# Layer 0 attention by pairs of heads, with packed values, in a four-stage transformer kernel

## The chip, the core and the metric

The kernel runs on one core of one Trainium2 chip. The metric is the device time in microseconds of one execution. The engines are TensorE (PE, its weight loads PEld), VectorE (DVE), ScalarE (ACT), GpSimd (POOL) and the engine that issues most transfers (SP).

## The reference

Eight sequences of 256 tokens with 256 features pass four stages, each added to its input through a tanh gate. Only the first is touched by the change:

```
xn = layernorm(x);  q, k, v = xn@Wq+bq, ctx@Wk+bk, ctx@Wv+bv   # 16 heads of 16
scores = q @ k.T / 4          # per head, 256 x 256, blocks of 64 keys:
scores = where(key < end of the query's block of 64, scores, -1e9)
x = x + tanh(g) * (softmax(scores) @ v @ Wo + bo)
# then: mixture of experts (8 experts, top 2), attention with 16 heads of 64, a second mixture
```

## The kernel before

The program has three phases, one after the other. Phase A does layer 0's attention and the routing of the first mixture, phase B the experts, phase C the rest. Phase A takes about the first 310 us.

Phase A loops over eight batches (one sequence of 256 tokens each). Batches 0, 1 and 7 are unrolled, 2 to 6 are one hardware loop, and two steps "8" and "9" drain what is left. Within a batch the order of each engine is written out by hand and the engines meet through semaphores. A batch has 16 slots s, and four groups g of four heads (g = s // 4):

- PE computes the scores of a group (L912 to L926): four heads at a time in four row groups of the array, 32x64 tiles, into the four banks S_BANK. It waits (L918) until ACT has taken all the scores of the group before, since there is one set of score banks.
- DVE reduces the maxima of a group (L718, L719): two instructions for each two heads.
- ACT takes the exponentials (L512): two instructions a head, each followed by a read of the accumulated sum.
- PE transposes the probabilities of the group before (`turn`, L899 to L910): three 128x128 transposes a head into one of two banks T_BANK. ACT copies heads 0 and 1 of the group to pT (L530), DVE heads 2 and 3 (L732).
- PE multiplies them with the values (`values`, L928 to L952) two groups after the scores: four heads in four column tiles of 32 partitions, of which 16 hold results. ACT copies this to oT (L537). There are four such results a batch, so oT has four parts.
- The jobs in the lists PE_A and DVE_A (L72 to L76) lie between: the projections xT, qk0, qk1, v of this and the next batch, in the same bank as the values (O_BANK); and for the batch before, in bank 7, the inverse sums rT, their broadcasts bc0 and bc1 (DVE scales oT to oTn, L632), the output projection wo0 and wo1 (L859, four products of 128x128 by 128x256 each, half of whose rows are zero), the router rt and the ranks (two batches back).
- DVE does the expert's rows xs (L601), the choices (L612 to L616, L654) and the positions (L673 to L680). POOL normalises, takes roots (L405 to L410), the skip (L416, L419) and the scatter of xs (L425). SP loads the next context after v (L325), behind 12 MB of expert weights (L319, L320).

In a batch the ACT order is: copies of pT, copy of oT after `values`, then the exponentials.

## Time and profile before

| | us |
|---|---|
| median of 3 runs (1207.01 to 1208.88) | 1208.43 |
| profiled execution, its own time | 1205.96 |
| its span, first to last instruction | 1204.2 |
| PE busy | 1048.7 |
| DVE busy | 693.6 |
| ACT busy | 500.3 |
| POOL busy | 196.6 |
| mean granted TensorE clock | 0.95 |

The span is cut by the profile in 40 slices of 30 us; phase A is the first ten. Busy times of PE are those of pipelined instructions, whose modelled ends overlap; what one costs beside others is the distance from its start to the next start.

### The profile page before, as it was taken

Reading aid. Unit: us, or ns where it says so; the run is one execution under the profiler, and the core shown is the slowest. Engines: PE = TensorE matmul, PEld = TensorE weight load, DVE = VectorE, ACT = ScalarE, POOL = GpSimd, SP = SyncE. Lnnn points to the kernel's source line nnn. Section 1 sums busy time; section 2 is a strip of 40 time slices with the busy share of each in tenths; the row PEclk is TensorE's granted clock in tenths of the full one; section 3 lists DMA queues with packets and bytes.
Section 4 is the critical chain, followed back from the end, with each engine's and each line's share of the span. In section 5 each row is a group of like instructions: output and inputs, shape, how many; then the busy total and the mean of one; then the engine's idle time right before and its main releaser. Section 6 shows DMA issues by size and latency. Waiting matters only on the chain. (4 is left out here: it accounts for less than half of the span.)

```text
span 1204.2 us, 23723 instructions
## 1 busy us (share of the span) xinstructions
PE 1048.7 (87%) x7658; PEld 794.2 (66%) x7659; DVE 693.6 (58%) x1596; ACT 500.3 (42%) x1665; POOL 196.6 (16%) x252
## 2 busy tenths in 40 slices
PE   2588888886299999995689999999999999999987
PEld 2466666664156666663577788787887878878765
DVE  3456676764322222223577677776867778676653
ACT  1577667762022222223354453444434344353312
POOL 4304443434200000003240101101001110000000
PEclk9899899987599999998799999999999999999998
DMA  8800000000311111112400000101001010000000
GB/s 260 291 10 28 26 19 21 26 15 35 132 50 46 44 44 48 44 48 78 154 25 4 27 1 1 36 0 35 0 0 35 0 35 0 8 2 1 10 9 10
DMA packets 38866, 49.84 MB, mean 41 GB/s; under 512 B 6528, under 2 KB 33536, under 8 KB 38816
## 3 DMA queue, kind: packets, MB, share of 16 engines
q1 hardware_dynamic: 34352, 40.28, 10.1%
q0 software_dynamic: 3120, 8.52, 2.2%
q10 hardware_dynamic: 1344, 0.40, 0.2%
q8 instruction: 29, 0.48, 0.2%
q14 instruction: 21, 0.17, 0.0%
HBM read 36.60 MB, written 12.58 MB: 41 GB/s over the span
## 5 line engine op out<-in xcount | busy, mean ns | idle before, releaser
L1448 ACT ACTIVATE prob<-heads_bank,nmax 128x256 f32<-128x256 f32 x256 | 119.8, 476 | 142.2 <-DVE nmax L1692 142.2
L1128 PE MATMUL heads_bank<-w_up,xgT 128*128 x236 | 110.6, 606 | 0.8 <-ACT xgT L1074 0.8
L1101 DVE TENSOR_TENSOR hh<-heads_bank,sg 128x512 f32<-128x512 f32 x39 | 27.0, 692 | 141.0 <-ACT sg L1080 141.0
L512 ACT ACTIVATE prob<-heads_bank,nmax 128x128 f32<-128x128 f32 (+1 forms) x256 | 104.2, 433 | 9.4 <-DVE nmax L719 9.4
L1698 DVE COPY wv<-heads_bank 128x512 f32<-128x512 f32 x128 | 87.6, 685 | 10.3 <-PE heads_bank L1837 9.4
L1692 DVE TENSOR_REDUCE nmax<-heads_bank 128x2 f32<-128x512 f32 x128 | 82.0, 682 | 17.8 <-PE heads_bank L1848 16.5
L1837 PE MATMUL heads_bank<-ident,prob 128*128 128x128 f32 x512 | 84.5, 288 | 2.3 <-DVE wv L1698 2.3
L1837 PEld LDWEIGHTS heads_bank<-ident,prob 128*128 128x128 f32 x512 | 54.0, 141 | 36.5 <-issue 20.4
L1128 PEld LDWEIGHTS heads_bank<-w_up,xgT 128*128 128x128 f32 x236 | 44.4, 195 | 49.7 <-issue 49.7
L1140 PE MATMUL bank<-w_dn,hT 128*128 x312 | 73.9, 380 | 0.9 <-DVE hT L1108 0.9
L1861 PE MATMUL heads_bank<-wv,V 128*64 128x256 f32 x512 | 70.3, 396 | 0.0
L1423 ACT ACTIVATE pre<-pre 128x256 f32<-128x256 f32 x64 | 26.7, 418 | 95.8 <-DVEq L1648 95.8
L1311 POOL TENSOR_SCALAR lnw<-mv 128x2 f32<-128x2 f32 x16 | 3.6, 223 | 377.0 <-DVE mv L1490 220.3
L1603 DVE TENSOR_TENSOR qk_lo<-bank,qk_hi 128x512 fp32r<-128x512 f32 x64 | 44.2, 691 | 30.5 <-ACT qk_hi L1406 29.4
L1140 PEld LDWEIGHTS bank<-w_dn,hT 128*128 128x128 f32 x312 | 56.3, 190 | 7.6 <-issue 1.6
L1819 PE MATMUL bank<-wd,hT 128*128 128x256 f32 x256 | 59.0, 385 | 2.4 <-DVE hT L1582 2.4
L1794 PE MATMUL bank<-wo,wk 128*128 128x256 f32 x256 | 58.0, 379 | 0.6 <-DVE xp L1622 0.6
L512 ACT ACTIVATION_READ_ACCUMULATOR prob<-heads_bank,nmax 128x1 f32 x256 | 55.9, 218 | 0.0
L1819 PEld LDWEIGHTS bank<-wd,hT 128*128 128x128 f32 x256 | 48.4, 193 | 9.0 <-issue 2.8
L718 DVE TENSOR_REDUCE nmax<-heads_bank 128x2 f32<-128x256 f32 x64 | 26.9, 420 | 46.5 <-PE heads_bank L924 45.9
L1794 PEld LDWEIGHTS bank<-wo,wk 128*128 128x128 f32 x256 | 47.5, 190 | 6.9 <-DVE xp L1622 1.0
L1448 ACT ACTIVATION_READ_ACCUMULATOR prob<-heads_bank,nmax 128x1 f32 x256 | 52.0, 203 | 0.0
(300 smaller groups left out, 2716.5 us busy)
## 6 DMA issues: line engine op xcount, KB each, us to landing
w_up<-w_upT SPq DMA_DIRECT2D x8, 1024.0 KB, 14.1
xg<-rows_in SPq DMA_DIRECT2D x39, 128.0 KB, 2.0
rows_out<-yy SPq DMA_DIRECT2D x39, 128.0 KB, 1.7
w_dn<-w_downT SPq DMA_DIRECT2D x8, 512.0 KB, 12.2
cT<-ctxT SPq DMA_DIRECT2D x8, 256.0 KB, 2.8
cT_raw<-ctxT SPq DMA_DIRECT2D x8, 256.0 KB, 2.7
out<-ob SPq DMA_DIRECT2D x8, 256.0 KB, 2.1
x_all<-x SPq DMA_DIRECT2D x1, 1792.0 KB, 12.7
```

The costliest lines, as they stand in the source:

```text
L512: return act.activation(prob[:, s % NPT, c0:c1], S_BANK[s % G0][:, c0:c1], ACT.Exp, bias=nmax[:, s // G0 % 2, t, s % G0:s % G0 + 1], accum ...
L1101: dve.tensor_tensor(hh[:, u, :], U_BANK[u][:], sg[:, u, :], ALU.mult).then_inc(h_ready, 1)
L1128: ins = pe.matmul(o[:], xgT[:, u, c * P:c * P + P], w_up[:, bass.ds(e * (DC * 2 * HID) + (c * 2 * HID + half * HID), HID)], start=c == 0, ...
L1140: ins = pe.matmul(Y_BANK[:, 0:D], hT[:, u, c * P:c * P + P], w_dn[:, bass.ds(e * (HC * D) + c * D, D)], start=c == 0, stop=c == HC - 1)
L1448: ins = act.activation(prob[:, s % 4, t * S:t * S + S], S_BANK[s % 2][:, t * S:t * S + S], ACT.Exp, bias=nmax[:, s % 4, t:t + 1], accum_ou ...
L1603: dve.tensor_tensor(qk[1][:, p % 2, :], r[:], qk[0][:, p % 2, :].bitcast(F32), ALU.subtract).then_inc(taken, 1)
L1692: dve.tensor_reduce(nmax[:, (s + h) % 4, :], S_BANK[h][:].rearrange("p (t k) -> p t k", t=TT), AX.X, ALU.max, negate=True).then_inc(nmax_r ...
L1698: dve.tensor_copy(pT[:, (s - 2) % NPT1, :], T_BANK[:]).then_inc(pT_taken, 1)
L1794: ins = mm(r[:, 0:D], oTn[:, g, t * P:t * P + P], wo[:, g, :], start=g == 0, stop=g == NP1 - 1)
L1819: ins = mm(r[:, 0:D], hT[:, c, t * P:t * P + P], wd[:, c, :], start=c == 0, stop=c == FC - 1)
L1837: ins = pe.transpose(o[:, kt * S + t * P:kt * S + t * P + P], p[:, t * S + kt * P:t * S + kt * P + P], ident[:])
L1861: ins = mm(O_BANK[HD1 * j:HD1 * j + HD1, 0:S], V[:, g // 2 % 2, kt, g % 2 * P + HD1 * j:g % 2 * P + HD1 * j + HD1], pT[:, (2 * g + j) % NP ...
```

## The change

Everything lies in phase A.

- A batch has eight slots p, one for each pair of heads, and the score banks make two sets: pair p uses banks 2(p%2) and 2(p%2)+1. PE may compute pair p when ACT has taken pair p-2.
- `turn(b, p)` transposes pair p-1, its first head into T_BANK[0], which ACT copies, its second into T_BANK[1], which DVE copies. ACT copies after the exponentials of pair p.
- `values` runs twice a batch, for eight heads each: the value columns are laid out so that the even heads (a = 0) fill the first 16 partitions of a slot of 32 and the odd ones (a = 1) the last 16, and both accumulate into the same bank. So oT has two parts, there is one broadcast job bc, wo has two products a tile, and no reordering of the weights is needed. pT has ten buffers instead of eight.
- The jobs have new slots (PE_A, ACT_A, DVE_A). POOL waits for xs before it normalises, and does the skip of two batches back instead of one.
- Wo and bv are loaded by one transfer each; the zeroing of their buffers goes.

```
-PE_A = [(1, "proj", "qk1", 0), (1, "post", "rT", -1), (2, "post", "bc0", -1), (3, "turn2", "x2T", -2),
-        (4, "post", "bc1", -1), (5, "proj", "v", 0), (6, "route", "rt", -2), (8, "route", "rank", -2),
-        (9, "proj", "xT", 1), (10, "post", "wo0", -1), (13, "proj", "qk0", 1), (14, "post", "wo1", -1)]
+PE_A = [(0, "proj", "qk1", 0), (1, "turn2", "x2T", -2), (1, "post", "rT", -1), (2, "route", "rt", -2),
+        (3, "proj", "v", 0), (3, "post", "bc", -1), (4, "proj", "xT", 1), (5, "route", "rank", -2),
+        (5, "post", "wo0", -1), (6, "post", "wo1", -1), (7, "proj", "qk0", 1)]
+ACT_A = [(0, "proj", "qk1", 0), (1, "turn2", "x2T", -2), (3, "proj", "v", 0), (4, "proj", "xT", 1),
+         (7, "proj", "qk0", 1)]
+DVE_A = [(1, "post", "rT", -1), (2, "route", "rt", -2), (3, "post", "bc", -1), (6, "post", "wo0", -1),
+         (7, "post", "wo1", -1)]
+KEPT_AT = [0, 1, 2, 3, 4, 1, 2, 3]
+        def keep_free(eng, b, p):
+            read = b * 2 + (-1 if p < 2 else 0 if p < 6 else 1)
+            if later(b) or p >= 6:
+                eng.wait_ge(out_ready, read)
...
             def batch(b, tail, post, front):                       # POOL
                 if front:
+                    if tail:
+                        pool.wait_ge(xs_ready, b - 1)
                     normalise(b + 1)
                     front_shift(b + 1)
                 if tail:
+                    post_skip(b - 2)
                     scatter(b - 2)
                 if post:
                     post_root(b - 1)
-                    post_skip(b - 1)
...
+                for p in range(NPAIR):                             # ACT
+                    N = b * NPAIR + p
+                    for f, job, bt in due(ACT_A, p, b, post, heads, front, tail):
+                        consume(fam[f], job, bt)
+                    if p == 2 and post:
+                        act.wait_ge(out_ready, b * 2)
+                        act.copy(oT[:, 1, :], O_BANK[:, 0:S]).then_inc(out_taken, 1)
+                    if p == 6 and heads:
+                        act.wait_ge(out_ready, b * 2 + 1)
+                        act.copy(oT[:, 0, :], O_BANK[:, 0:S]).then_inc(out_taken, 1)
                     if heads:
+                        act.wait_ge(nmax_ready, N + 1)
+                        for i in range(2):
+                            weigh(p, i, 0)
+                            weigh(p, i, 1).then_inc(probs_ready, 1)
+                    if p >= 1 and heads or p < 1 and post:
+                        keep_free(act, b, p)
+                        act.wait_ge(pT_ready, N * 2 - 1)
+                        act.copy(pT[:, 2 * KEPT_AT[p - 1], :], T_BANK[0][:, 0:384]).then_inc(pT_first, 1)
...
+                for p in range(NPAIR):                             # DVE
+                    if heads:
+                        dve.wait_ge(scores_ready, N + 1)
+                        dve.tensor_reduce(nmax[:, p % 2, 0, :], heads_bank[:, two, 0:P], AX.X, ALU.max, negate=True)
+                        dve.tensor_reduce(nmax[:, p % 2, 1, :], heads_bank[:, two, P:3 * P], ...)
+                    if p == 0 and tail: expert_rows(b - 2)
+                    if p == 4 and tail: second_choice(b - 2)
+                    if p == 5 and tail: ranks(b - 2)
+                    for f, job, bt in due(DVE_A, p, b, post, heads, front, tail): consume(fam[f], job, bt)
+                    if p >= 1 and heads or p < 1 and post:
+                        dve.wait_ge(pT_ready, N * 2)
+                        dve.tensor_copy(pT[:, 2 * KEPT_AT[p - 1] + 1, :], T_BANK[1][:, 0:384]).then_inc(pT_last, 1)
+                    if p == 5 and tail: positions(b - 2)
+                    if p == 0 and post: invert(1)
+                    if p == 5 and heads: invert(0)
...
+            def turn(b, p):                                        # PE
+                N = b * NPAIR + p
+                for i, taken in enumerate((pT_first, pT_last)):
+                    pe.wait_ge(probs_ready, N * 2 - 1 + i)
+                    if later(b) or p >= 2:
+                        pe.wait_ge(taken, N - 1)
+                    ... three transposes into T_BANK[i]
+            def scores(b, p):
+                if p % 4 == 0:
+                    fam["proj"].wait_taken(pe, f"qk{c}", b)
+                if later(b) or p >= 2:
+                    pe.wait_ge(probs_ready, N * 2 - 2)
+                ... for t, n, and i in range(2): one product of 32x64 by 32x(64 .. 256)
+            def values(c, b, tail, front, heads):
+                pe.wait_ge(pT_first, pairs); pe.wait_ge(pT_last, pairs)      # pairs = 8b + 4c + 4
+                for a in range(2):
+                    for kt in range(TT):
+                        for j in range(G0):
+                            ... stop=a == 1 and kt == 1
             def batch(b, tail, post, front, heads=True):
+                for p in range(NPAIR):
+                    if heads: scores(b, p)
+                    if p == 2 and post: values(1, b - 1, tail, front, heads)
+                    if p == 6 and heads: values(0, b, tail, front, heads)
+                    for f, job, bt in due(PE_A, p, b, post, heads, front, tail): fill(fam[f], job, bt)
+                    if p >= 1 and heads or p < 1 and post: turn(b, p)
...
-                    for g in range(G0):                            # wo0, wo1
+                    for g in range(2):
```

## Rows read from the trace of the kernel before

**Rows 1.** Stretches: length, busy PE, PEld, DVE, ACT, POOL (instructions), granted clock, DMA share, GB/s.

```profile
61.92:89.12 27.20, 24.56 (x293) 18.02 (x293) 16.23 (x36) 21.14 (x85) 0.00 (x0) 0.94 0.04 11
...
119.38:152.10 32.72, 27.76 (x310) 20.58 (x310) 21.55 (x60) 22.32 (x87) 13.24 (x15) 0.90 0.07 24
...
215.45:245.87 30.42, 25.34 (x310) 18.84 (x310) 21.45 (x60) 22.32 (x87) 13.23 (x15) 1.00 0.08 26
...
276.12:299.00 22.88, 14.08 (x79) 9.65 (x71) 9.68 (x39) 2.49 (x8) 10.05 (x12) 0.70 0.07 24
```

**Rows 2.** Waits, batches 2 to 6: engine, line, waited for, total us, times, longest.

```profile
ACT oT L537 <- PE bank L950: 24.2, 20, 2.5
...
PE bank L869 <- DVE xs L601: 9.8, 5, 2.0
...
PE bank L859 <- DVE base L668: 6.1, 5, 1.2
```

**Rows 3.** Timeline of PE in batch 3: start, us, engine, line, operation.

```profile
136.05 0.95 PE L878 MATMUL bank<-wr,x2T 128*128 128x8 f32 x8
...
143.87 0.27 PE L908 MATMUL bank<-ident,prob 128*128 128x128 f32 x1
...
144.62 0.91 PE L924 MATMUL heads_bank<-kT,qz 32*64 32x64 f32 x32
145.46 0.86 PE L950 MATMUL bank<-pT,V 128*32 128x256 f32 x16
146.25 0.33 PE L908 MATMUL bank<-ident,prob 128*128 128x128 f32 x1
...
146.96 1.11 PE L838 MATMUL bank<-xnT,wq 128*128 128x256 f32 x4
...
148.77 1.89 PE L859 MATMUL bank<-wo,oTn 128*128 128x256 f32 x8
150.50 0.27 PE L908 MATMUL bank<-ident,prob 128*128 128x128 f32 x1
```

**Rows 4.** Timeline of ACT in batch 3.

```profile
133.49 0.38 ACT L512 ACTIVATE prob<-heads_bank,nmax 128x128 f32<-128x128 f32 x1
...
136.68 0.63 ACT L501 COPY V<-bank 128x512 f32<-128x512 f32 x1
...
149.05 1.02 ACT L491 ACTIVATE qz<-bank,bqm,turn_mask 128x256 f32<-128x256 f32 x2 [0.67 <-PE bank L838]
...
150.32 0.37 ACT L512 ACTIVATE prob<-heads_bank,nmax 128x128 f32<-128x128 f32 x1
```

**Rows 5.** Timeline of DVE in batch 3.

```profile
125.29 2.29 DVE L601 TENSOR_SCALAR xs<-xp,mv,lnw 128x256 f32<-128x256 f32 x2
...
141.63 0.16 DVE L666 TENSOR_TENSOR rw<-bank,base 128x16 f32<-128x16 f32 x1
...
143.03 0.19 DVE L673 TENSOR_TENSOR rw<-oh,rw 128x16 f32<-128x16 f32 x2
...
144.22 0.48 DVE L638 SCALAR_TENSOR_TENSOR xp<-bank,gates,x_all 128x256 f32<-128x256 f32 x1 [0.35 <-PE bank L859]
...
145.59 0.42 DVE L718 TENSOR_REDUCE nmax<-heads_bank 128x2 f32<-128x256 f32 x1
...
147.46 1.01 DVE L732 COPY pT<-bank 128x384 f32<-128x384 f32 x2
```

**Rows 6.** Timeline of PE at the end of batch 0.

```profile
54.99 2.04 PE L838 MATMUL bank<-xnT,wq 128*128 128x256 f32 x4 [7.75 <-DMA cT<-ctxT]
```

**Rows 7.** Timeline after batch 7: DVE, PE, DVE; last, POOL in batch 3.

```profile
279.33 0.73 DVE L601 TENSOR_SCALAR xs<-xp,mv,lnw 128x256 f32<-128x256 f32 x2
...
289.57 3.75 PE L859 MATMUL bank<-wo,oTn 128*128 128x256 f32 x8 [0.56 <-DVE base L668]
...
298.80 0.18 DVE L643 BATCH_NORM_AGGREGATE mv<-st 128x2 f32<-128x6 f32 x1
...
147.37 0.96 POOL L425 DMA_INDIRECT rows_in<-xs,pos  x1 [0.30 <-issue]
```

More of the change, by code:

```diff
@@ L622, in consume @@
                 r = f.bank(job)
-                if job in ("rT", "bc0", "bc1", "wo0", "wo1", "rt"):
-                    f.wait_ready(dve, job, bt)
+                f.wait_ready(dve, job, bt)
                 if job == "rT":
@@ L734, in batch @@
-                    if s == 9 and heads:
+                    if p == 5 and heads:
                         dve.wait_ge(probs_ready, b * NH + 8)
                         invert(0)
-                    if s == 9 and tail:
-                        positions(b - 2)
-                    if s == 2 and tail:
-                        expert_rows(b - 2)
-                    for f, job, bt in due(DVE_A, s, b, post, heads, front, tail):
-                        consume(fam[f], job, bt)
-                    if s == 7 and tail:
-                        second_choice(b - 2)
@@ L745, in batch @@
-                    if s % G0 == 1 and isinstance(b, int) and b == 0:
-                        for b1 in range(max(2, g * 2), g * 2 + 2):
-                            front_stats(b1)
+                    if p >= 1 and p < B - 1 and isinstance(b, int) and b == 0:
+                        front_stats(p + 1)
             dve.wait_ge(x_loaded, 16)
@@ L892, in _ @@
             pe.wait_ge(bvb_done, 1)
[L893 to L894 removed]
+            for g in range(2):
+                ins = mm(fam["post"].bank("rT")[:, 0:D], bvb[:, g, :], wo[:, g, :], start=g == 0, stop=g == 1)
             ins.then_inc(crow_ready, 1)
@@ L926, in scores @@
                 ins.then_inc(scores_ready, 1)
-            def values(b, i, heads, tail, front):
-                g = (i - 2) % G0
-                G = b * G0 + i - 2
-                pe.wait_ge(pT_first, G * 2 + 2)
-                pe.wait_ge(pT_last, G * 2 + 2)
-                if later(b) or g >= 1:
-                    pe.wait_ge(out_taken, G)
-                if i == 0 and heads:
-                    fam["proj"].wait_taken(pe, "qk0", b)
-                if i == 1 and heads:
-                    fam["proj"].wait_taken(pe, "qk1", b)
-                if i == 1 and tail:
-                    fam["turn2"].wait_taken(pe, "x2T", b - 2)
-                if i == 2:
+            def values(c, b, tail, front, heads):
+                n = b * 2 + c
+                pairs = b * NPAIR + 4 * c + 4
+                pe.wait_ge(pT_first, pairs)
+                pe.wait_ge(pT_last, pairs)
+                if later(b) or c:
+                    pe.wait_ge(out_taken, n)
+                if c == 1 and heads:
+                    fam["proj"].wait_taken(pe, "qk1", b + 1)
+                if c == 1 and tail:
+                    fam["turn2"].wait_taken(pe, "x2T", b - 1)
+                if c == 0:
@@ L952, in values @@
                 ins.then_inc(out_ready, 1)
             def batch(b, tail, post, front, heads=True):
-                for s in range(NH):
-                    g = s // G0
-                    G = b * G0 + g
-                    turned = s >= 4 and heads or s < 4 and post
-                    if s % G0 == 0:
-                        if turned:
-                            turn(b, g, 0)
-                            turn(b, g, 1)
-                        if heads:
-                            scores(b, g)
-                        if s >= 8 and heads or s < 8 and post:
-                            values(b, g, heads, tail, front)
-                        if turned:
-                            turn(b, g, 2)
-                            turn(b, g, 3)
-                    for f, job, bt in due(PE_A, s, b, post, heads, front, tail):
-                        fill(fam[f], job, bt, G - 1 if f == "proj" and (later(b) or g >= 2) else None)
+                for p in range(NPAIR):
+                    if heads:
+                        scores(b, p)
+                    if p == 2 and post:
+                        values(1, b - 1, tail, front, heads)
+                    if p == 6 and heads:
+                        values(0, b, tail, front, heads)
+                    for f, job, bt in due(PE_A, p, b, post, heads, front, tail):
+                        if job == "v" and later(b):
+                            pe.wait_ge(out_taken, b * 2)
+                        if job == "qk0":
+                            pe.wait_ge(out_taken, b * 2 + 1)
+                        fill(fam[f], job, bt)
+                    if p >= 1 and heads or p < 1 and post:
+                        turn(b, p)
```

215 lines of the change are left out of this document (81 added, 134 removed).

## The prediction

> **What bounds the kernel now.** I read the page first (phase A is the first ten of forty slices), then the stretches batch by batch, then the waits of batches 2 to 6, then the timelines of PE, ACT and DVE side by side through one batch. The chain of waits on the page starts from the end of the kernel and hardly names phase A; since B and C begin when A has ended and are not edited, a microsecond saved in A is one saved in the whole.
>
> In A no engine is full. Batch 1 takes 27.20 us, batch 3 32.72, batch 6 30.42, and the last stretch, 22.88 us, is the drain after batch 7's last exponentials; batches 2 to 6 run from 89.12 to 245.87, 31.35 us each [rows 1]. In batch 6 PE is busy 25.34 us of 30.42, DVE 21.45, ACT 22.32. The reader is to see engines in turns: ACT stands 24.2 us in 20 waits before the copy of oT, for the values; PE stands 9.8 us before x2T for xs and 6.1 us before wo for the ranks [rows 2]. The groups of four serialise: scores wait for the last exponential of the group before, maxima for scores, exponentials for maxima. The clock is a part of it: 1.00 with 30.42 us in batch 6, 0.90 with 32.72 us in batch 3 [rows 1], so 1.3 us for each batch of the mean 0.95; in batch 3 PE stood before x2T, where DVE wrote xs for 2.29 us [rows 5].
>
> **Prices.** On PE at the full level, start to start [rows 3]: six transposes (two heads) 0.71 (146.25 to 146.96), scores of four heads 0.84, values of four heads 0.79 (145.46 to 146.25), a projection pair qk 1.81 up to wo (146.96 to 148.77; I take 1.9 with the change of shape behind it), wo 1.73 for eight records (148.77 to 150.50), the router 0.81 (136.05 to 136.86 in the same view; the row shows 0.95 with its end). ACT [rows 4]: exponentials of four heads 3.19 (133.49 to 136.68), so 1.60 a pair; qz and kT 1.27 (149.05 to 150.32); V 0.63 at most. DVE [rows 5]: maxima of four heads 1.87 (145.59 to 147.46), 0.94 a pair; two copies of pT 1.01, so 0.45 to 0.5 each, and I take ACT's as the same; ranks, positions and the first xp are 0.3, 0.8 and 0.5.
>
> **Part by part.**
> - wo: two products a tile in place of four. 1.73 becomes 0.86, twice: -1.73 us of PE a batch. bc0 and bc1 become bc: about -0.3 of PE, -0.6 of DVE (one product with oT fewer), and two oT copies fewer on ACT. Values: the same 64 records a batch, now 1.58 us twice: nothing.
> - Scores by pairs. Not shown before, so bounds: below, half of the four heads' 0.84, 0.42; above, 0.84, if the last tile of a head sets the time and the other two heads were beside it. A product of 256 columns over two records takes 0.43 in the full array (1.73 us for four of them [rows 3]); the tile with 128 and 256 columns then needs 0.65 by itself. So the upper end is nearer: I take 0.84 with the entry, +3.4 us of PE a batch. At the lower end the period below would be about 2.5 us shorter, for the six of the eight that lie on the path.
> - The array changes its tiling more often: 18 times a batch for 12. Six transposes before scores take 0.75 (143.87 to 144.62) and before a full-array product 0.71 [rows 3], so a change costs some 0.04, 0.2 us a batch: inside the 0.84. The Trainium skill (TensorEngine Tiling (Array Packing), section Tiling Modes, under Key Properties) says that changing the mode drains the engine. If the drain were the whole tail of a transpose's record (0.27 less the 0.11 between starts, 0.16 us), six more would cost 1.0 us a batch and the forecast would be near 1200 in place of 1193; the rows show the smaller price, and the sum uses them.
> - ACT's transposed copy now stands behind the exponentials of its pair, so T_BANK[0] is held 1.6 us longer and `turn(p+1)` waits for it. The bare ring spans two pairs: from the end of one pair's exponentials to the start of the next but one 0.45 + 0.7 + 0.84 + 0.1 + 0.94 = 3.0, and 1.6 for these: 4.6, or 2.3 to 2.4 a pair, 19 a batch. PE's jobs (13 us) come on top only where they stand in the ring.
> - POOL: it waits for xs, so DVE's 2.29 us become the 0.73 of a quiet POOL [rows 5, 7], and xs moves to slot 0, where qk1, a turn and the next scores (3.4 us of PE) hide it. If that cover went, 2 us before x2T return, as now. Behind POOL's wait stand xn (due at slot 4, ready by 5 us) and the skip, due at wo0: both have over 8 us. The scatter, four issues of 0.96 and 0.30 [rows 7], stands ahead of the root; it ends just as the root is due in a batch.
> - wo's zeroing, the loads of Wo and bv: up to 1.4 us of start, but lost: batch 1's qk0 waits at 54.99 for the context behind the expert weights [rows 6]. These wait for x, which is not changed. Batch 0 has 7.75 us of slack.
>
> **The walk through a batch.** I laid the new orders side by side with these prices, 0.05 for a semaphore and 0.12 to 0.15 for PE's tail. The path from one batch's first scores to the next, in us:
> 1. scores 0 0.84, qk1 1.92, ACT 0.14 and 1.26, exponentials 0 1.60, copy 0.45: 6.2.
> 2. turn 1 0.70, scores 2 0.84, values 1.58, router 0.81, turn 2 0.65, scores 3 0.84, v 1.73: 13.35.
> 3. V 0.66, exponentials 3 1.60, copy 0.45, turn 4 0.70, scores 5 0.85: 17.6. ACT's row of 1.60 is on the path here since v is wanted before it.
> 4. DVE's copy, maxima 5 and ranks 1.9, wo0 0.9, turn 5 0.65, then DVE again (copy, positions, inverse, maxima 6, xp 0) 3.1: 24.2. The values of slot 6 and scores 6 lie beside this, 0.6 us shorter.
> 5. wo1 0.85, turn 6 0.65, scores 7 0.85, qk0 1.9, ACT 0.15 and 1.26: 29.85.
> PE works some 25 us of this, and its longest stand is 1.7 us, before wo0, with busy stretches on both sides; so I expect the granted clock near 1.00 in these batches.
>
> **The sum.** Batches 2 to 6: 5 x (31.35 - 29.85) = 7.5. Batch 7 (no projections for a next batch): 30.25 to its last exponential now (245.87 to 276.12), 29.2 then: 1.05. Batch 1: its first scores no longer wait for the pair behind qk0, 60.2 in place of 61.92, but its walk is 26.3 plus some 2 at the lower clock, against 27.20: 0.5 in all. The drain: now 22.88 us to the statistics of wo1 at 298.98 [rows 1, 7]. New: last turn, copies and inverse 1.7, x2T and its ACT part 1.8, values 1.6, router 0.9, choices with oTn 3.4 (thirteen small operations 0.21 apart and 0.7), ranks 0.9, then at the low clock wo0 1.87 (half of 3.75 [rows 7]) and wo1 the same with 2.2 of xp and statistics: 16.2, and 1.0 because the scatter now stands in front of the root. 5.7 saved. Together 15. The profiled execution, 1205.96 (span 1204.2 and 1.8 around it), becomes 1191; the median of the runs is 2.5 above it, so 1208.43 - 15 = 1193.4.
>
> **Rivals.**
> - *Only the drain and one good batch.* The five batches keep their 31.35 us, because the clock still falls or each of some forty waits costs 0.04 more than walked. For: the stands before wo (1.2 us each now [rows 2]) get longer, not shorter, and the walk has no slack for late issues. Against: prices are start to start, with such costs in them. 15 - 9 = 6: 1202.
> - *Lockstep.* ACT does a slot's projection copy ahead of its exponentials, PE does the slot's job ahead of its turn, so nothing overlaps the jobs: ring 19.4 and jobs 13 make 32.4, and ACT's qz and kT, twice 1.27, 34.9. Taking 34 us a batch: 5 x 2.65 + 1 for batch 7 + 1 for batch 1 - 6 for the drain: +9, 1218. It decides from a batch of 32.4 us on. Place: ACT before qz at slots 0 and 7 and before oT at 2 and 6. For: ACT has only one pair in hand now, not two. Against: in the walk PE's turn p and scores p+1 run while ACT works on pair p.
> - *The pair's scores are cheap* (0.42) and DVE is quicker between: 27 us a batch. 15 + 17 = 32: 1176. Against it the tile of 0.65.
> - *It cancels*: 31.5 to 32.4 a batch against the drain, within 0.2%: 1208.
>
> **Numbers.** Forecast 0.52 (its own range 1187 to 1200), only the drain 0.18, lockstep 0.15, cheap scores 0.06, cancelled 0.09. Faster by over 0.2%, 2.4 us, which is about what can be told here: 0.52 + 0.18 + 0.06 = 0.76; same 0.09; slower 0.15. The range 1184 to 1209 leaves out lockstep and most of cheap scores, some 0.2.
>
> **What would show it.** Distance from a batch's first scores to the next near 29.9, clock 0.98 or more; scores of a pair 0.75 to 0.85 to the next PE start; wo half as long; xs 0.8 and no PE wait before x2T over 0.5; PE's longest waits before wo0 (ranks) and turn 1 and 4 (ACT's copy); batch 1's qk0 again at about 55; the drain near 17 us. A batch over 32.4, or ACT waiting over 10 us a batch, would make it wrong; so would a qk0 of batch 1 that comes late because batch 0 lost its slack.

## The result

The changed kernel takes 1196.66 us (median of 8 runs, 1192.79 to 1201.72), the one before 1207.45 in the same rounds (8 runs, 1202.97 to 1208.88). (Other rounds gave the kernel before 1206.0 to 1207.8.) The ratio is 0.9919, with a 95% interval of 0.9896 to 0.9942: faster by 0.8%. The profiled execution has a span of 1195.7 us against 1204.2, so 8.5 us of the 10.8 between the medians can be followed in the traces.

### The profile after

The page of the changed kernel: the head, the busy times, and the granted clock in 40 slices of 30 us.

```profile
span 1195.7 us, 23529 instructions
...
PE 1051.5 (88%) x7574; PEld 789.0 (66%) x7575; DVE 682.1 (57%) x1584; ACT 495.1 (41%) x1649; POOL 195.8 (16%) x252
...
PEclk9799999986599999997799999999999999999998
```

PE, which has fewer products of wo and bc and not more score products, is busy 2.8 us more than before (1048.7). Slices 3 to 8 hold the batches 1 to 6, slice 9 most of batch 7 (clock digit 8), and slice 10 its end and the drain (6). The stretches, from a batch's first scores to the next batch's (columns as in [rows 1]): batches 1 to 6, then the time from batch 7's first scores on.

```profile
58.31:85.83 27.52, 24.58 (x282) 17.36 (x283) 16.49 (x36) 20.64 (x83) 0.89 (x2) 1.00 0.04 11
85.83:116.61 30.78, 26.36 (x299) 18.88 (x300) 19.80 (x59) 21.54 (x86) 13.24 (x16) 1.00 0.09 27
...
208.91:239.59 30.68, 26.35 (x299) 18.88 (x300) 19.81 (x59) 21.45 (x85) 13.18 (x15) 1.00 0.08 26
239.59:269.60 30.01, 26.67 (x268) 18.42 (x268) 17.00 (x52) 19.42 (x80) 8.76 (x10) 0.83 0.04 15
269.60:294.00 24.40, 13.48 (x96) 8.64 (x95) 12.17 (x44) 4.08 (x14) 12.85 (x19) 0.70 0.08 27
```

Set beside [rows 1]: every one of batches 2 to 6 now takes 30.7 to 30.8 us at a granted clock of 1.00, where batch 3 took 32.72 at 0.90 and batch 6 took 30.42 at 1.00. PE is busy 26.35 us in a batch for 25.34, so at equal clock the new batch is the longer one, by 0.3 us. What a batch gained is the clock.

The table below adds up to phase B, the first load of xg. It has all kernels of the study; the first two lines are the result. "End" is from batch 7's first scores to that load. What follows the load is 881.4 to 882.2 us in every kernel, so all differences lie in phase A.

| kernel | median | ratio [95%] | first scores of batch 1 | batch 1 | batches 2-6, mean | end | span |
|---|---|---|---|---|---|---|---|
| before | 1207.45 | | 61.92 | 27.20 | 31.35 | 76.46 | 1204.2 |
| changed | 1196.66 | 0.992 [0.990, 0.994] | 58.31 | 27.52 | 30.75 | 74.30 | 1195.7 |
| 1 POOL's edit alone, in the old kernel | 1199.69 | 0.992 [0.990, 0.994] | 61.76 | 28.28 | 30.06 | 76.95 | 1199.0 |
| 2 changed, POOL's edit undone | 1198.27 | 0.993 [0.991, 0.995] | 56.92 | 27.51 | 30.74 | 74.13 | 1194.0 |
| 3 changed, one set of banks | 1309.17 | 1.084 [1.081, 1.087] | 68.89 | 41.55 | 44.28 | 85.65 | 1299.0 |
| 4 changed, exponentials first | 1208.96 | 1.002 [1.000, 1.003] | 58.68 | 27.30 | 33.04 | 73.58 | 1206.4 |
| 5 changed, ranks first | 1186.77 | 0.985 [0.982, 0.988] | 56.74 | 27.51 | 29.85 | 69.50 | 1184.4 |
| 6 both of 4 and 5 | 1192.17 | 0.989 [0.986, 0.991] | 58.55 | 27.41 | 30.63 | 69.51 | 1190.4 |
| 7 changed, loads in parts | 1198.81 | 0.994 [0.991, 0.996] | 58.04 | 32.57 | 30.75 | 74.32 | 1200.6 |
| 8 changed, wo products twice | 1215.57 | 1.007 [1.005, 1.010] | 57.53 | 29.24 | 33.69 | 74.53 | 1211.9 |
| 9 before, POOL's edit and ranks first | 1188.10 | 0.983 [0.981, 0.986] | 61.45 | 27.03 | 28.97 | 73.48 | 1188.3 |
| 10 as 5, positions later everywhere | 1193.74 | 0.989 [0.987, 0.991] | 58.18 | 27.52 | 29.34 | 77.49 | 1192.0 |
| 11 as 5, positions later in batches 2-6 | 1185.38 | 0.981 [0.979, 0.983] | 56.79 | 27.51 | 29.33 | 71.05 | 1183.6 |
| 12 as 9, scores issued in halves | 1190.11 | 0.985 [0.983, 0.988] | 61.71 | 25.83 | 29.01 | 74.04 | 1188.3 |

From the first two lines the 8.5 us are: start -3.6, batch 1 +0.3, batches 2 to 6 -3.0, end -2.2. The end has two parts of opposite sign: to batch 7's last exponential it takes 33.6 us for 30.25 before, and from there to the last statistics 17.3 us for 22.9 [rows 1, 7].

The waits of the changed kernel in batches 2 to 6 (columns as in [rows 2]).

```profile
ACT qz L499 <- PE bank L826: 18.8, 10, 2.7
...
ACT oT L540 <- PE bank L939: 11.0, 5, 2.2
...
ACT V L509 <- PE bank L831: 9.7, 5, 1.9
...
PE bank L847 <- DVE base L666: 6.8, 5, 1.4
PE bank L897 <- ACT pT L553: 6.7, 10, 0.9
PE heads_bank L915 <- ACT kT L501: 4.9, 5, 1.0
```

Of the two PE waits in [rows 2], the one before x2T (9.8 us) is gone, and the one before wo for the ranks is still there, 6.8 us for 6.1. ACT's wait for values is 11.0 us in 5 waits, 3.4 in 5 more, for 24.2; it waits for projections instead, where it has nothing else in hand.

PE's timeline through batch 5, from its first scores to batch 6's; the rows between are transposes or stand between marked ones.

```profile
178.14 0.88 PE L915 MATMUL heads_bank<-kT,qz 32*64 32x64 f32 x16 [0.99 <-ACT kT L501]
178.95 1.13 PE L826 MATMUL bank<-xnT,wq 128*128 128x256 f32 x4
...
184.58 0.30 PE L897 MATMUL bank<-ident,prob 128*128 128x128 f32 x1 [0.88 <-ACT pT L553]
...
190.10 1.99 PE L831 MATMUL bank<-wv,cT 128*128 128x256 f32 x8
...
198.08 1.13 PE L847 MATMUL bank<-wo,oTn 128*128 128x256 f32 x4 [1.36 <-DVE base L666]
199.05 0.27 PE L897 MATMUL bank<-ident,prob 128*128 128x128 f32 x1
...
202.75 1.13 PE L847 MATMUL bank<-wo,oTn 128*128 128x256 f32 x4 [0.63 <-DVE xp L636]
...
207.10 0.27 PE L897 MATMUL bank<-ident,prob 128*128 128x128 f32 x1
...
208.91 0.88 PE L915 MATMUL heads_bank<-kT,qz 32*64 32x64 f32 x16 [0.99 <-ACT kT L501]
```

Two things are to be seen. Scores of a pair take 0.81 us to the next start (178.14 to 178.95), the price of four heads before. And PE still stands before wo0 for `base`, the last operation of the ranks, which DVE makes after the maxima of pair 5. ACT's rows of the same batch show what a handover costs.

```profile
192.13 0.59 ACT L509 COPY V<-bank 128x512 f32<-128x512 f32 x1 [1.94 <-PE bank L831]
...
207.39 1.02 ACT L499 ACTIVATE qz<-bank,bqm,turn_mask 128x256 f32<-128x256 f32 x2 [2.67 <-PE bank L826]
...
208.66 0.37 ACT L523 ACTIVATE prob<-heads_bank,nmax 128x128 f32<-128x128 f32 x1
```

PE goes on to its next work at 207.10, ACT takes qk0 at 207.39; ACT goes on to its next work at 208.66, PE's scores begin at 208.91. These two handovers cost 0.29 and 0.25 us over the distance from start to start.

### The profile page after: what moved, and what is told of

The parts are those of the page before. It is cut to its first block and busy times, and to the rows that moved or that the text cites. A ratio compares the mean times of both kernels' runs of the same rounds, so it can differ in the third digit from the quotient of the medians.

```text
span 1195.7 us, 23529 instructions
## 1 busy us (share of the span) xinstructions
PE 1051.5 (88%) x7574; PEld 789.0 (66%) x7575; DVE 682.1 (57%) x1584; ACT 495.1 (41%) x1649; POOL 195.8 (16%) x252
## 5 line engine op out<-in xcount | busy, mean ns | idle before, releaser
L727 DVE COPY pT<-bank 128x384 f32<-128x384 f32 x64 | 35.7, 557 | 56.8 <-PE bank L899 55.4
L915 PE MATMUL heads_bank<-kT,qz 32*64 32x64 f32 (+3 forms) x1024 | 58.3, 316 | 7.8 <-ACT kT L501 7.2
L1591 DVE TENSOR_TENSOR qk_lo<-bank,qk_hi 128x512 fp32r<-128x512 f32 x64 | 44.2, 691 | 30.5 <-ACT qk_hi L1394 29.3
L523 ACT ACTIVATION_READ_ACCUMULATOR prob<-heads_bank,nmax 128x1 f32 x256 | 57.6, 225 | 0.0
```

The source lines that it names most:

```text
L523: return act.activation(prob[:, 2 * (p % 2) + i, c0:c1], S_BANK[2 * (p % 2) + i][:, c0:c1], ACT.Exp, bias=nmax[:, p % 2, t, i:i + 1], accu ...
L915: ins = mm(S_BANK[j][CHUNK * n:CHUNK * n + CHUNK, o0:o0 + seen], qz[rows, c, a, q0:q0 + CHUNK], kT[rows, c, 0:seen], start=True, stop=True)
```

## The experiments

The question that the table puts first: the change has a POOL edit, a new order by pairs, a packed product, new loads and a new drain. Which of them gives the time?

### 1 and 2: POOL's edit alone, and everything but it

Experiment 1 is the kernel before with this:

```
                 if front:
+                    if tail:
+                        pool.wait_ge(xs_ready, b - 1)
                     normalise(b + 1)
                     front_shift(b + 1)
                 if tail:
+                    post_skip(b - 2)
                     scatter(b - 2)
                 if post:
                     post_root(b - 1)
-                    post_skip(b - 1)
```

> The kernel before with the POOL edit alone (POOL waits for xs ahead of normalise, the skip goes two batches back, behind it). Theory 1, that the gain of batches 2 to 6 is a clock gain from the end of PE's 2 us stand before x2T: xs falls from 2.29 to about 0.75 us, x2T comes 1.5 us sooner, the granted clock of batches 2 to 6 goes from 0.96 to 1.00, a batch from 31.35 to 29 to 29.5 us, the whole to about 1195, as fast as the full change. Rival, that pairs and two sets of banks carry the gain: a batch stays above 30.5 and the whole ends at 1203 to 1206.

1199.69 us, 0.992. Batches 2 and 3 of experiment 1:

```profile
90.04:119.43 29.39, 25.57 (x309) 18.79 (x310) 20.37 (x60) 22.17 (x87) 13.22 (x15) 1.00 0.10 29
119.43:150.50 31.07, 27.30 (x309) 19.95 (x309) 20.48 (x60) 22.25 (x87) 13.22 (x15) 0.95 0.08 25
```

and its xs, on DVE, beside [rows 5]:

```profile
125.34 0.73 DVE L603 TENSOR_SCALAR xs<-xp,mv,lnw 128x256 f32<-128x256 f32 x2
```

Three lines moved or added in the old kernel's POOL order, with none of the pairs, give 8 of the 11 us (5.2 of 8.5 between the spans of the traces). The mean batch, 30.06 us, and the time lie between the two expectations. At the full clock a batch of the old order then takes 29.4 us, 1.4 less than the changed kernel's 30.75; two batches in five still fall to 0.95 and 31.1. The row says why: xs takes 0.73 us in place of 2.29, and PE's wait before x2T falls from 9.8 us in five batches to 2.2. In the kernel before, POOL had the addition x_all and the subtraction xn (1.27 and 1.10 us) beside it:

```profile
125.11 1.27 POOL L419 TENSOR_TENSOR x_all<-xp,xt 128x512 f32 x1 [0.21 <-POOL xt L416]
126.33 1.10 POOL L387 TENSOR_TENSOR xn<-x_all,mv 128x512 f32 x1
```

xs ended at 127.58, behind both of them (127.43), and not at 126.02. The Trainium skill (SBUF — State Buffer, section SBUF: two separate sides) says that GpSimd and some forms of VectorE's instructions take a shared port pair for a whole instruction, and the other blocks. The traces agree in this pair: each of the two instructions of xs lasts about as long as the GpSimd instruction beside it, and the 1.56 us that xs is longer by are gone when POOL waits. They don't agree for every GpSimd instruction, as experiment 2 shows.

Experiment 2 is the changed kernel with the same edit undone (`post_skip(b - 1)` behind the root, no wait).

> The changed kernel with POOL's old order (no wait for xs, the skip right behind the root). xs takes about 2.3 us again. Theory 1a: slot 0 of the new order (qk1, a turn, scores 1, 3.4 us of PE) hides that, PE's wait before x2T stays under 0.5 us, the batch stays at 30.8 to 31.0 us and the whole at 1197 to 1199; the cure in the changed kernel is then the place of xs, not the quiet POOL. Rival: the wait of 1 to 2 us before x2T and the clock's falls come back, a batch takes 32 and the whole 1205.

1198.27 us for 1196.66, and the batches are those of the changed kernel, to 0.03 us:

```profile
84.43:115.21 30.78, 26.36 (x299) 18.90 (x300) 20.00 (x59) 21.50 (x86) 13.25 (x16) 1.00 0.08 27
```

xs was expected to take 2.3 us again, and takes 0.90:

```profile
117.08 0.90 DVE L599 TENSOR_SCALAR xs<-xp,mv,lnw 128x256 f32<-128x256 f32 x2
```

The same edit is worth 8 us in one order and nothing that can be told in the other. Two reasons: at slot 0 xs runs beside another POOL operation (xt, 2.47 us for two instructions with one tensor as input each), which costs it 0.17 us and doesn't block it; and PE has 3.4 us of other work before it needs x2T. So the new order by itself had taken PE's wait before x2T away; the diff holds two cures of one wait.

### 3: the two sets of banks

The changed kernel, with scores that wait for the pair before in place of the pair before that; the banks stay two sets.

```
-                if later(b) or p >= 2:
-                    pe.wait_ge(probs_ready, N * 2 - 2)
+                if later(b) or p >= 1:
+                    pe.wait_ge(probs_ready, N * 2)
```

> The changed kernel with one wait harder: the scores of pair p wait for the exponentials of pair p-1, as if there were one set of banks. If the second set is what makes pairs bearable: from one pair's last exponential to the next pair's first 0.05 + 0.81 + 0.1 + 0.94 us are bare, 3.5 us a pair, 28 a batch and about 4 to 5 of ACT's jobs on top, so 32 to 33 us a batch, the whole near 1212. Rival, that ACT's waits are for PE's jobs and not for scores: under 31.3 us a batch, the whole at 1200 or below.

1309.17 us. The sign is as expected, the size is not: 44 us a batch for 32 to 33.

```profile
154.03:197.89 43.86, 34.21 (x299) 23.46 (x300) 19.99 (x59) 21.59 (x85) 13.20 (x16) 0.81 0.05 18
```

Both DVE and ACT are as busy as in the changed kernel (19.8 and 21.5 us), PE 34.2 us for 26.35 because the granted clock is 0.81. PE's own work is longer by 7.9 us through the clock; if all of that lay on the path, the batch would be some 36 us at the full clock (an estimate from these two rows), near the 34 to 34.9 us of the prediction's lockstep rival. So this is probably that lockstep, with a second cost that the rival left out: the clock.

### 4, 5 and 6: who stands before whom

Two waits of the changed kernel looked avoidable. In 4 ACT takes a pair's exponentials ahead of the copies of qk1, v and qk0, so that it doesn't stand for projections:

```
-                    for f, job, bt in due(ACT_A, p, b, post, heads, front, tail):
-                        consume(fam[f], job, bt)
+                    jobs = due(ACT_A, p, b, post, heads, front, tail)
+                    ... x2T and xT here, as before
...
+                    ... qk1, v, qk0 here, behind the exponentials and the copy of pT
```

In 5 DVE makes the ranks ahead of the maxima of slot 5:

```
                     N = b * NPAIR + p
+                    if p == 5 and tail:
+                        ranks(b - 2)
                     if heads:
                         ... maxima
...
-                    if p == 5 and tail:
-                        ranks(b - 2)
```

Experiment 6 has both edits.

> The changed kernel with ACT's order turned in slots 0, 3 and 7: the exponentials of the pair first, then the copies of qk1, v and qk0. In the changed kernel ACT stands 1.1, 1.9 and 2.7 us ahead of these with the pair's maxima ready. If these waits are on the path: 0.5 to 1 us less a batch, 1 to 2 us less at the end of batch 0 where qk0 waits for the context, the whole about 1190. Rival, that PE sets the pace and the bank is freed later (qk1 taken 0.9 us later at slot 0 delays x2T, kT 0.4 us later delays scores 0): no change or slower, 1196 to 1199.

> The changed kernel with one move on DVE: in slot 5 the ranks come ahead of the maxima of pair 5. In the changed kernel PE stands 1.36 us before wo0 in every batch, for DVE's copy, maxima and then ranks. Theory: this leg is on the path, so 0.8 us a batch, and the stand falls to some 0.5 us, after which the clock of batch 7 and of the drain's start holds longer: the whole near 1190. Rival: the exponentials of pair 5 start 0.4 us later and ACT and the values take the place: under 0.2 us a batch, the whole at 1195 to 1197.

> The same move together with ACT's exponentials ahead of the copies of qk1, v and qk0 (the order that cost 12 us by itself, with the granted clock at 0.90 to 0.95 in batches 2 to 6 and wo0, turn 5 at half speed behind PE's stand). Theory: that order is only slower by the clock, and the stand before wo0 is what lets the clock fall; with the stand gone the clock is 1.00 again and a batch takes 29.3 to 29.8 us, the whole near 1189. Rival: the order costs time by itself (the bank freed later): over 30.7 us a batch at clock 1.00, 1197 or more.

4 took 1208.96 us: all of the gain is lost, which neither of its expectations had. 5 took 1186.77 us, 10 below the changed kernel by the medians, 8.6 by the ratios to the kernel before. 6 took 1192.17, between its two expectations. Two batches of experiment 4, and two of its wo0 and wo1:

```profile
118.73:152.42 33.69, 29.38 (x299) 20.55 (x300) 19.93 (x59) 21.75 (x85) 13.20 (x16) 0.90 0.07 23
185.60:217.58 31.98, 27.80 (x300) 20.03 (x300) 19.81 (x59) 21.82 (x85) 13.23 (x16) 0.95 0.07 25
```

```profile
138.43 1.13 PE L852 MATMUL bank<-wo,oTn 128*128 128x256 f32 x4 [1.36 <-DVE base L671]
...
144.78 1.94 PE L852 MATMUL bank<-wo,oTn 128*128 128x256 f32 x4
```

The second row is a product of wo at the half clock, 6 us behind the stand. Experiment 5, batch 6 and batch 7's first 30 us, and wo0 in batch 5:

```profile
203.74:233.52 29.78, 26.35 (x300) 18.88 (x300) 19.87 (x59) 21.34 (x85) 13.21 (x15) 1.00 0.08 26
233.52:263.50 29.98, 24.32 (x291) 17.35 (x292) 20.04 (x60) 21.70 (x89) 10.37 (x13) 1.00 0.06 19
```

```profile
192.91 1.13 PE L847 MATMUL bank<-wo,oTn 128*128 128x256 f32 x4 [0.46 <-DVE base L666]
```

The stand before wo0 is 0.46 us for 1.36, which is the 0.9 us by which the batch is shorter, and in the first 30 us of batch 7 the clock is 1.00 where the changed kernel had 0.83. The end is 4.8 us shorter (69.50 for 74.30). Batches and end make 9.3 us; the other 1.6 of the 11.3 between the two spans come before the first scores of batch 1, where the edit does nothing yet. Experiment 6 tells the two costs of 4 apart:

```profile
85.96:116.24 30.28, 26.25 (x299) 18.89 (x300) 19.86 (x59) 21.58 (x85) 13.20 (x16) 1.00 0.09 28
116.24:147.42 31.18, 27.90 (x299) 19.98 (x300) 19.86 (x59) 21.69 (x85) 13.20 (x16) 0.95 0.07 25
```

At the full clock ACT's new order costs 0.4 us a batch (30.28 for 29.87 in 5), and the fall to 0.95 in two batches 0.9 more. I take the reason from the walk, and no run isolates it: scores 0 of the next batch wait for qz and kT, and these now stand behind 1.6 us of exponentials. PE's wait for kT there is 1.7 us in the first of these batches, for 1.0 in experiment 5, which fits.

### 7: the start

The changed kernel with the loads of Wo and bv in four parts each, as many transfers as before:

```
-            act.dma_start(wo[:], v["Wo0"].rearrange("(c p) n -> p c n", p=P)).then_inc(wo_loaded, 16)
+            for j in range(4):
+                act.dma_start(wo[32 * j:32 * j + 32], ...[32 * j:32 * j + 32]).then_inc(wo_loaded, 16)
```

(and the same for bv.)

> The changed kernel with Wo and bv of layer 0 loaded in four transfers each, as before, in place of one each. Theory: the number of small transfers ahead of x decides when x has landed, the expert weights start and the context of batch 1 comes: qk0 of batch 1 starts near 55.0 us instead of 53.4, the whole 1.5 us longer, 1198 to 1199. Rival: the 1.6 us between the two traces is chance of the run: qk0 of batch 1 at 53 to 54, the whole within 0.5 us of the changed kernel.

1198.81 us, which can't be told from the changed kernel's. PE's first qk0 for batch 1 starts at 54.99 before [rows 6], at 53.43 in the changed kernel, and here at

```profile
53.95 1.10 PE L827 MATMUL bank<-xnT,wq 128*128 128x256 f32 x4 [2.03 <-DMA cT<-ctxT]
```

SP's wait for x is 7.1 us before, 5.6 after and 6.6 here. But the 0.5 us can't be put down to the number of transfers: experiment 8 has the changed kernel's loads, and its qk0 comes as late, with SP's wait for x at 5.6 us:

```profile
54.04 1.10 PE L826 MATMUL bank<-xnT,wq 128*128 128x256 f32 x4 [0.69 <-DMA cT<-ctxT]
```

The context lands at 53.1 to 53.9 us in all ten traces of the changed kernel and its variants, and at 54.6 to 54.9 in the four of the old one. So something in the change brings it about 1 us or more forward, and the number of transfers isn't shown to be it. The 4.9 us that the span is longer by than the changed kernel's lie in batch 1, at a clock of 0.83:

```profile
58.04:90.61 32.57, 29.64 (x282) 20.28 (x283) 16.81 (x36) 20.64 (x84) 0.89 (x2) 0.83 0.03 9
```

### 8: the packed product

The changed kernel with each product of wo issued twice (`for g in (0, 1, 0, 1)`), so that wo has its old length.

> The changed kernel with each of the output projection's product pairs done twice, the second overwriting the first, so that wo takes four products a tile as before. Theory: wo0 and wo1 both lie on the path, 0.86 us each, so 1.7 us a batch, 32.5 us at clock 1.00, and some 3.7 us more in the drain at half clock: the whole 1210 to 1213, which would be what packing is worth. Rival: other engines are late at these places and the packing hides: up to 3 us, 1200.

1215.57 us, above the expected 1210 to 1213. A batch at the full clock takes 32.39 us, and four at the lower clock 34 us:

```profile
120.89:154.96 34.07, 29.71 (x308) 21.49 (x308) 19.80 (x59) 21.55 (x86) 13.23 (x16) 0.95 0.07 23
222.83:255.22 32.39, 28.07 (x307) 20.38 (x307) 19.80 (x59) 21.46 (x85) 13.19 (x15) 1.00 0.07 24
```

So packing returns 1.7 us a batch on the path at the full clock (32.39 for the changed kernel's 30.68), as the prediction counted, and 3.3 where the clock falls too. The 3.7 us expected of the drain did not come: the end takes 74.53 us for 74.30, at a higher clock than the changed kernel's (0.95 for 0.85 in batch 7, 0.82 for 0.67 in the drain).

### 9 and 12: the old order with the two small edits, and scores in halves

Experiment 9 asks what pairs and packing are worth together. It is experiment 1 with the ranks moved there too: `ranks(b - 2)` between the two pairs of maxima of stage 8, in place of behind them.

> The kernel before, with its old order of scores (pairs in lockstep, unpacked output projection, old loads), and with two edits: GpSimd's subtraction of xs taken ahead of the skip additions, as the change has it, and VectorE's ranks of the finished batch put between the two pairs of maxima of stage 8 instead of behind them. Theory 1 (what the changed kernel gains in batches 2 to 6 is the clock and nothing else; order by pairs and the packed product are together a loss of about 1 us a batch at full clock): the batches take 28.5 to 29.4 us at a granted clock of 0.98 to 1.00, against 29.88 of the changed kernel with the same order of ranks; with the old end, which is 5.5 us longer, and the old start, 3.3 us longer, the time is 1190 to 1197. Theory 2 (the order by pairs is worth something in the batches): the batches take 30.4 us or more, or the clock still falls in two or more of them, and the time is 1199 to 1205.

1188.10 us, 0.983, below theory 1's range; the batches are within it. The last of them:

```profile
204.31:233.35 29.04, 25.65 (x310) 18.81 (x310) 20.40 (x60) 22.32 (x87) 13.24 (x15) 1.00 0.08 27
```

All of batches 2 to 6 take 28.9 to 29.0 us at 1.00. With the ranks moved there too the order by pairs takes 29.85 (experiment 5): pairs and packing together cost 0.9 us a batch, 4.4 us in five. They get it back outside: first scores of batch 1 come 4.7 us earlier and the end is 4.0 us shorter. The two kernels, 0.983 [0.981, 0.986] and 0.985 [0.982, 0.988], can't be told apart. Part of the 0.9 us is the place of other jobs and not the pairs: with the positions moved as well (experiment 11, below) the order by pairs takes 29.33, 0.36 more than here.

Experiment 12 is 9 with the 32 score products of a group issued in halves, the sixteen of heads 0 and 1 first:

```
-                for t, (o0, o1) in enumerate(((0, P), (P, 3 * P))):
+                for t, o0, o1, j0 in [(t, o[0], o[1], j0) for j0 in (0, 2) for t, o in enumerate(((0, P), (P, 3 * P)))]:
                     for n in range(2):
-                        for j in range(G0):
+                        for j in (j0, j0 + 1):
```

> The kernel before with GpSimd's xs first and the ranks between the maxima (batches of 28.95 us at clock 1.00, 1188.1 us), and with the sixteen score products of a group issued as two halves: all eight of heads 0 and 1, then all eight of heads 2 and 3, with one signal at the end as before. Nothing else changes; this prices scores by pairs by itself. Theory 1 (a pair of heads costs as much as four, 0.81 us for 0.84): a group's scores take 1.6 us or more to the next start of the array; four groups lie on the path, so a batch takes 31.5 to 32.2 us and the time is 1201 to 1206. Theory 2 (the 0.81 of a pair in the changed kernel is mostly the change of shape and the wait of the engine behind it): a group takes 0.9 to 1.1, a batch 29.2 to 30, and the time is 1189 to 1194.

1190.11 us, batches of 29.0. The numbers are near theory 2's (the group and the batch a little below) and far from theory 1's, yet what it was to say of the pairs does not follow. The timeline of PE in experiment 12:

```profile
145.56 0.94 PE L928 MATMUL heads_bank<-kT,qz 32*64 32x64 f32 x32 [0.78 <-ACT prob L514]
146.43 0.86 PE L954 MATMUL bank<-pT,V 128*32 128x256 f32 x16
```

32 products take 0.87 us to the next start, in halves, and 0.84 in the old order; 16 products of one pair take 0.81. The last products of the changed kernel's pair start at 178.64, 0.50 us behind the first, and take 0.37; those of the old kernel's four heads start 0.51 us behind the first (145.13 for 144.62). So the second half lies beside the first, in the other half of the array's row groups, in whatever order they are issued: a pair by itself pays the time of one tile's chain of products and leaves half of the tiles idle. The Trainium skill (TensorEngine Tiling (Array Packing), section Tiling Modes, under Key Properties) says that tiles operate independently, and this trace agrees.

### 10 and 11: the stand before wo1

In the changed kernel and in 5 PE stands 0.63 us before wo1, for xp 0, behind the positions on DVE. Experiment 10 is 5 with `positions(b - 2)` behind the jobs of slot 6; 11 has that only in batches 2 to 6 and leaves it in slot 5 for batch 7 and the drain:

```
+                    if p == 6 and tail and front:      # 10: no "and front"
+                        positions(b - 2)
                     if p >= 1 and heads or p < 1 and post:
                         ... copy of pT
+                    if p == 5 and tail and not front:  # 10: not there
+                        positions(b - 2)
```

> The changed kernel with the ranks of the finished batch ahead of the maxima of slot 5, as in the run before that had this edit, and with the positions (xp0, xp1, the copies and the scatter) moved from the end of slot 5 to the end of slot 6, so that the packed product of rows 128 to 255 doesn't stand behind DVE's one-hot sums. Theory 1 (PE's stand of about 0.6 us ahead of the second packed product is on the path): a batch takes 29.2 to 29.4 us against 29.88, time 1182 to 1184. Theory 2 (DVE and ScalarE are then the ones that PE waits for in slots 6 and 7, so the stand only moves): a batch takes 29.8 to 30.1 us, time 1186 to 1188. If the scatter of the positions comes too late for the gather of the next stage, the end grows by 0.6 to 1.2 us in either case.

> The changed kernel with the ranks ahead of the maxima of slot 5 in every batch and with the positions at the end of slot 6 only in batches 2 to 6; batch 7 and the drain have them in slot 5 again. The run that moved them everywhere had batches of 29.3 us against 29.9 and lost it behind batch 7, where the last scatter and with it the root and the skip came some 7 us later. Theory 1 (that loss is the place of the positions in the drain): batches 2 to 6 take 29.3 to 29.4 us, the end from batch 7's first scores to phase B is the 69.5 us of the run with the ranks alone, time 1183 to 1185. Theory 2 (the late positions of the batches themselves carry over, through the clock of batch 7 or the scatter of batch 5): the end takes 72 us or more, time 1187 or more.

10 took 1193.74 us, outside both expectations. Its batches are as the first theory has them (29.31 to 29.38), and still it is 7 us slower than 5:

```profile
203.10:232.41 29.31, 26.35 (x300) 18.87 (x300) 21.12 (x59) 21.33 (x85) 13.28 (x15) 1.00 0.08 27
232.41:262.00 29.59, 25.54 (x287) 18.07 (x287) 19.58 (x59) 20.76 (x86) 9.03 (x11) 0.94 0.04 15
```

Its end takes 77.49 us for 69.50. In batch 7 the clock falls again (0.94), though PE's stand before wo0 is as short as in experiment 5 (0.55 us there, with wo0 at 1.10 us):

```profile
251.46 2.05 PE L847 MATMUL bank<-wo,oTn 128*128 128x256 f32 x4 [0.56 <-DVE base L666]
```

And the scatter of batch 6's rows in the drain comes at 281.87 where experiment 5 has it at 274.96, though 10 began batch 7 1.1 us earlier; root and skip stand behind the scatter on POOL.

```profile
281.87 1.10 POOL L435 DMA_INDIRECT rows_in<-xs,pos  x1 [10.69 <-DVE pos L678]
```

In 11 the batches keep 29.3 us and the end is 71.05: most of it was the place in the drain, and 1.5 us is not. These 1.5 us are batch 7's again (30.6 us to its last exponential for 29.0 in experiment 5), where wo0 takes 2.04 us behind a stand of 0.56. It took 1185.38 us, 0.981 [0.979, 0.983], the lowest median of the study; against 9 and 5 the intervals overlap. Batch 6:

```profile
201.65:230.96 29.31, 26.35 (x300) 18.88 (x300) 21.14 (x59) 21.29 (x85) 13.26 (x15) 1.00 0.08 27
```

## Why the prediction came out as it did

The time of 1196.7 lies 3.3 us above the forecast, in its own range of 1187 to 1200. The gain forecast was 15 us; it is 10.8 between the medians and 8.5 between the traces. The total hides errors of both signs, by its steps:

- *Batches 2 to 6: 7.5 us forecast, 3.0 measured.* This is the step that was mis-sized. The walk gave 29.85 us and the trace 30.77. Set side by side at the marks of batch 5, its five legs come to +0.24, +0.40, +0.06, -0.29 and +0.51. The two large ones hold the handovers that were short. I gave 0.12 to 0.15 us for PE's tail and took ACT's work from start to next start. V is taken 2.03 us after v begins, where 1.73 was in the walk; qz begins 0.29 behind PE's next start; the scores begin 0.25 behind ACT's next start, where I had 0.05 for a semaphore. Start-to-start prices are too short wherever another engine waits. These three handovers are 0.64 of the 0.92 us. PE's own prices were short too: a turn takes 0.75 to 0.78 us to the next scores (199.05 to 199.80) where the walk had 0.65 or 0.70, and the router 0.91 for 0.81; the fourth leg and the values (1.44 for 1.58) gave some of it back. The rival that named it ("each of some forty waits costs 0.04 more than walked") had the right cause in part, but only a few handovers were short, by 0.1 to 0.3 each.
- *And the 3.0 are the clock's.* The forecast took 31.35 as the old price, of which 0.93 was clock (31.35 for the 30.42 of batch 6; the 1.3 of the prediction's first part doesn't come out of its rows): 5 x 0.93 = 4.65 us came back as expected (1.00 in all five), and 5 x 0.33 = 1.65 us were lost to the longer batch. The walk itself was to give 2.85. Experiments 1 and 9 show that the clock and more could be had without the pairs.
- *The two prices of the pairs were near*: 0.81 for 0.84 forecast, wo at 0.97 for 0.86, and 1.7 us a batch returned by packing (experiment 8). The change of tiling was put at 0.04 us and takes some 0.09: the last transpose at 181.33, the scores at 181.53, 0.20 for the pitch of 0.11 between transposes. The Trainium skill (TensorEngine Tiling (Array Packing), section Tiling Modes, under Key Properties) says that a change of mode drains the engine; the trace shows a price between mine and the 0.16 us that I worked out for a whole drain.
- *Start: 1.7 us forecast for the first scores of batch 1, 3.6 measured.* The step "lost", for the loads, failed: the context came 1.56 us earlier (53.43 for 54.99), since x's load and with it the queue behind it ended earlier (SP waits 5.6 us for x, for 7.1). Which edit does that is not shown (experiment 7). The other 0.35 us lie between qk0 and the scores.
- *Batch 1: a loss of 1.1 us forecast, 0.3 measured* (27.52 for 27.20). The walk put some 2 us on it for the lower clock, and the clock was 1.00.
- *Batch 7: 1.05 us forecast as gain, 3.3 lost.* The walk took nothing off for the clock here. Two slices of the changed kernel in batch 7:

```profile
252.00:258.00 6.00, 4.95 (x58) 3.63 (x56) 4.62 (x15) 4.24 (x19) 0.00 (x0) 1.00 0.00 0
258.00:264.00 6.00, 4.63 (x30) 3.22 (x26) 2.32 (x11) 2.63 (x11) 0.00 (x0) 0.55 0.01 1
```

The low clock comes with the stand of 1.37 us before wo0, which ends at 259.46: wo0 takes 2.05 us for 1.13. With the stand at 0.55 (experiment 5) the clock holds here, but in experiments 10 and 11 it falls with a stand of 0.56. So the stand alone is not the cause.
- *Drain: 5.7 forecast, 5.6 measured*, to the last statistics. At the low clock wo took 2.04 us for 1.87.

```profile
284.46 2.04 PE L847 MATMUL bank<-wo,oTn 128*128 128x256 f32 x4 [0.56 <-DVE base L666]
```

- *POOL's edit.* xs came to 0.73 and PE's wait before x2T went, as forecast; that the edit does it was wrong, since the move of xs to slot 0 does it alone (experiment 2).
- *Lockstep* (0.15) did not come. Its mark was ACT waiting over 10 us a batch; ACT's waits in the whole list come to 45.9 us in five batches, 9.2 each, so it was not far. What keeps it off is the second set of banks: without it a batch takes 44 us (experiment 3).

Start -3.6, batch 1 +0.3, batches -3.0, batch 7 +3.3, drain -5.6: the total came near by luck of signs, a start that was given away and a batch 7 that was not seen.

Two things are not settled. The same stand of 1.36 us before wo0 leaves the clock at 1.00 in batches 2 to 6 of the changed kernel, and in experiment 4 the half clock follows it; a stand of 0.56 leaves it or loses it in batch 7 (experiments 5, and 10 and 11). The runs show which orders lose the clock and don't say why. And the start: the changed kernel and experiments 2, 5, 8, 10 and 11 have the same code up to the first scores of batch 1, and these come at 56.74 to 58.31 us. From qk0 to these scores it is 4.88 us at a clock of 0.65 in the changed kernel's trace and 3.49 at 1.00 in experiment 5's. So a difference of 1.5 us at the start, between two traces, is not to be put down to an edit.

## What to carry to other kernels

Price a chain that crosses engines with the handovers added: here the three that were measured cost 0.25 to 0.38 us behind the start-to-start time of the work before them, and what the walk had left out of them, 0.64 us a batch, made up the whole gain that the walk was to give at the full clock (30.42 less 29.85). Before a reorder is credited with a gain, give the old kernel the small edits that come with it: two moves on POOL and DVE brought the old order to the time of the best reordered one, and the order by pairs, in which half a group of tiles takes as long as a full one, stayed 0.4 to 0.9 us a batch behind it in spite of the packing. And look at the order within the queue of the engine that another waits for: 0.4 us of ranks moved ahead of the maxima were worth some 9 us.

## What was not expected of the hardware

- Two more products of wo a tile cost 1.7 us a batch at the full clock and 3.3 with the clock they lose (experiment 8); an order that costs 0.4 us at the full clock costs 1.3 in the batches where the clock falls (6). These two edits have their own price and one through the clock, and the second is about as large as the first or larger.
- Two VectorE instructions on 128x256 values took 1.56 us longer beside two GpSimd instructions with two tensors as input (2.29 for 0.73), but only 0.17 longer beside a GpSimd operation with one (0.90, experiment 2).
- 32 score products of 32x64 took as long as 16 (0.84 or 0.87 us, and 0.81).
